# Eight more masked blocks of the squared-score attention read by VectorE and POOL in place of ScalarE

**Trace summary.** How to read it: one execution, slowest core, us unless ns; L and a number is a source line. 1 busy time by engine, 2 the same in 40 slices (tenths; PEclk the granted TensorE clock), 3 DMA queues, 4 the chain that set the end, 5 groups by cost and what they waited for, 6 DMA issues and landing times.

```text
span 875.8 us, 18930 instructions; the slowest of 8 cores (869.1 to 875.8 us)
## 1 busy us (share of the span) xinstructions
PE 716.4 (82%) x5202; PEld 285.3 (33%) x5202; DVE 650.8 (74%) x1200; ACT 585.4 (67%) x952; POOL 465.0 (53%) x687
## 2 busy tenths in 40 slices
PE   1688659789889887983878989999999999999963
PEld 1543223244344344441322333232323232222211
DVE  5657454987886777644689878999999998989214
ACT  0333138888988988971017787887788887877851
POOL 7530545878877875563541607564646654414241
PEclk9869679799999999975559999999999999999985
DMA  8801153230220220002021303012131312100100
GB/s 239 257 3 32 29 103 67 50 56 1 55 55 2 49 50 1 1 1 49 0 53 22 61 2 62 14 33 48 20 61 19 62 19 51 19 13 13 19 6 7
DMA packets 111413, 37.36 MB, mean 43 GB/s; under 512 B 105985, under 2 KB 108178, under 8 KB 111314
## 3 DMA queue, kind: packets, MB, share of 16 engines
q1 hardware_dynamic: 110720, 36.10, 19.7%
q10 hardware_dynamic: 594, 0.05, 0.0%
HBM read 13.07 MB, written 2.10 MB: 17 GB/s over the span
## 4 chain that ended last, share of the span: by engine, by line
PE 53%; DVE 16%; issue 10%; ACT 4%; POOL 4%; DMA 1%; DVEq 0%; ACTq 0%; SPq 0%; POOLq 0%
PE b_p_m L2488 12%; PE b_p_s L2510 8%; DVE d_peaks L2662 6%; PE b_p_o L1405 6%; PE b_p_o L2475 4%; PE b_p_s L1392 3%; DVE b_sq L1585 3%; PE b_p_m L1449 3%; PE b_p_s L2475 2%; PE b_p_m L2475 2%; ACT b_wt L2369 1%; PE b_p_s L2537 1%; PE b_p_o L2582 1%; PE b_p_o L2459 1%; ACT b_wt L1295 1%
## 5 line engine op out<-in xcount | busy, mean ns | idle before, releaser
L2662 DVE TENSOR_REDUCE d_peaks<-b_p_s 128x1 f32<-128x512 f32 x512 | 323.1, 682 | 38.9 <-PE b_p_s L2510 37.4
L2369 ACT ACTIVATE b_wt<-b_p_o 128x512 f32<-128x512 f32 x256 | 146.5, 607 | 21.9 <-PE b_p_o L2475 20.2
L2510 PE MATMUL b_p_s<-b_qkT 64*128 64x512 bf16 x384 | 129.3, 407 | 23.6 <-DVE d_peaks L2662 16.7
L1295 ACT ACTIVATE b_wt<-b_sq 128x2048 f32<-128x2048 f32 (+3 forms) x96 | 140.0, 1486 | 1.7 <-PE b_p_o L1405 1.3
L2488 PE MATMUL b_p_m<-b_wt,b_v_pad 128*32 128x512 f32 x1024 | 136.2, 604 | 1.1 <-ACT b_wt L2369 1.1
L1167 POOL TENSOR_TENSOR b_sq<-b_sq 128x1024 f32<-128x1024 f32 (+1 forms) x64 | 109.9, 1737 | 35.3 <-DVE b_sq L1585 35.3
L1279 ACT ACTIVATE b_sq<-b_p_s 128x1024 f32<-128x1024 f32 (+2 forms) x128 | 93.4, 761 | 43.0 <-PE b_p_s L1392 41.5
L1392 PE MATMUL b_p_s<-b_qkT 64*128 64x512 bf16 (+3 forms) x384 | 66.5, 353 | 34.6 <-DVE b_sq L1585 27.0
L2369 ACT ACTIVATE b_wt<-b_p_m 128x512 f32<-128x512 f32 x128 | 77.3, 604 | 18.6 <-PE b_p_m L2475 15.4
L1405 PE MATMUL b_p_o<-b_wt,b_v_pad 128*32 128x512 f32 (+3 forms) x768 | 89.2, 539 | 0.1
L2369 ACT ACTIVATE b_wt<-b_p_s 128x512 f32<-128x512 f32 x128 | 77.6, 606 | 13.9 <-PE b_p_s L2475 13.3
(11 more groups left out here) (420 smaller groups left out, 1268.4 us busy)
## 6 DMA issues: line engine op xcount, KB each, us to landing
a_w<-in_L_conv_W SPq DMA_DIRECT2D x16, 512.0 KB, 12.8
a_xt<-in_x SPq DMA_DIRECT2D x4, 256.0 KB, 5.6
t<-a_rows SPq DMA_DIRECT2D x4, 256.0 KB, 2.5
b_x_in<-t SPq DMA_DIRECT2D x8, 128.0 KB, 3.2
out<-b_y SPq DMA_DIRECT2D x8, 128.0 KB, 2.3
bc_hankel<-in_pos_ext SPq DMA_DIRECT2D x1, 512.0 KB, 11.2
bias_whole<-in_b_late SPq DMA_DIRECT2D x1, 456.0 KB, 3.8
b_qkT<-b_parts SPq DMA_TRANSPOSE x28, 4.5
```

What stands on the lines that cost most here:

```text
L1295: act.activation(wt[:, to:to + 2, :, 0:m], sq[:, of:of + 2, :, 0:m], ACT.Silu, scale=1.0 / D).then_inc(weighed, 2)
L2369: act.activation(wt[:, (EXPS * o + n) % RING, :], tile(n)[:, :], ACT.Exp, scale=SCALE).then_inc(s_used, 1)
L2510: pe.matmul(free_bank((m, r))[:, :].rearrange("p (j t) -> p j t", t=P), qkT[slot][rows, 0, j, g, :], qkT[slot][rows, 1, half * J // 2:(hal ...
L2662: dve.tensor_reduce(peaks[:, n, r:r + 1], bank((m, r))[:, :], X, ALU.max).then_inc(k_used, 1)
```

**Starting point.**

- time, 3 runs: 880.54 us median (876.93 to 889.26)
- profiled execution: 877.37 us, span of its slowest core 875.8 us
- busy, share of the span: PE 82%, VectorE 74%, ScalarE 67%, POOL 53%
- mean granted TensorE clock, 8 cores: 0.902 to 0.910
- stages of images 7 and 8: about 320 to 388 us

**Reference program.**

```python
q = jax.nn.silu(x @ Wq + bq)
k = jax.nn.silu(x @ Wk + bk)
v = jax.nn.silu(x @ Wv + bv)
...
scores = jnp.einsum('bhnd,bhmd->bhnm', qh, kh) / jnp.sqrt(jnp.float32(hd))
causal = jnp.tril(jnp.ones((S, S), dtype=bool))
scores = jnp.where(causal[None, None], scores * scores, 0.0)
self_attn = jnp.einsum('bhnm,bhmd->bhnd', jax.nn.silu(scores), vh)
```

**Change tried.** In the stages of the last two images (indices 6 and 7), units 4, 5, 10 and 11 move from ScalarE's list to that of VectorE and POOL. Each of them is 256 queries wide and holds two heads, so 128x512 elements. Their ScalarE square becomes a VectorE product with the triangle, and their POOL select a POOL square. The lists become lists by image, and the semaphores' counts are taken from them; the last hunk repeats the same totals.

```diff
@@ -488,6 +488,8 @@
 M_AHEAD = ("sX", "s0", "s1")
 UNREAD_AT = {(B_FIRST, 0): 14, (B_FIRST, 14): 6, (B_FIRST + 1, 10): 18}
 
+MORE_ON_DVE, MORE_ON_DVE_FROM = (4, 5, 10, 11), B - 2
+
 BIAS_PLACE = (2, 4, 8, 10, 14, 16, 20, 22)
 
 NORM_PLACE = {"early": {"total": 9, "centred": 11, "square": 12, "squares": 14, "power": 17, "normalise": 20},
@@ -1072,9 +1074,14 @@
 
         EARLY = 1
 
-        ON_DVE = [n for n in MASKED if UNITS[n][1] % 4 < 2]
-        ON_ACT = [n for n in range(N) if n not in ON_DVE]
-        SELECTED = [n for n in MASKED if n in ON_ACT]
+        BY_DVE = [[n for n in MASKED if UNITS[n][1] % 4 < 2 or (i >= MORE_ON_DVE_FROM and n in MORE_ON_DVE)] for i in range(B)]
+        BY_ACT = [[n for n in range(N) if n not in BY_DVE[i]] for i in range(B)]
+        SELECTED = [[n for n in MASKED if n in BY_ACT[i]] for i in range(B)]
+
+        def count(lists, i, n):
+
+            return sum(len(lists[k]) for k in range(i)) + lists[i].index(n) + 1
+
 
         cleared, parts_cleared = sem("cleared"), sem("parts_cleared")
         x_loaded = [sem(f"x_loaded{k}") for k in range(2)]
@@ -1100,7 +1107,7 @@
         self.scored, self.weighed, self.summed, self.o_copied = scored, weighed, summed, o_copied
         self.dve_read, self.act_squared, self.m_made, self.m_read, self.result_made = (
             dve_read, act_squared, m_made, m_read, result_made)
-        self.units, self.groups, self.on_dve, self.on_act = N, NG, len(ON_DVE), len(ON_ACT)
+        self.units, self.groups, self.on_dve, self.on_act = N, NG, sum(map(len, BY_DVE)), sum(map(len, BY_ACT))
         qkv_ahead = qkv[:, 0, :, :, :]
         xlT_ahead = xlT[:, 0, :, :]
         left_ahead = left[:, :, :, :].rearrange("p a j (h d) -> p (a j h) d", d=D)
@@ -1117,9 +1124,11 @@
 
         def scores_read(i, n):
 
-            if n in ON_DVE:
-                return dve_read, len(ON_DVE) * i + (ON_DVE.index(n) + 1)
-            return act_squared, len(ON_ACT) * i + (ON_ACT.index(n) + 1)
+            if i < 0:
+                return dve_read, 0
+            if n in BY_DVE[i]:
+                return dve_read, count(BY_DVE, i, n)
+            return act_squared, count(BY_ACT, i, n)
 
         def sync(sp):
             sp.dma_start(x_in[:, 0, :, :], image(src, 0)).then_inc(x_loaded[0], 16)
@@ -1161,13 +1170,13 @@
                 q, nx, o, p = st.image("prep"), st.image("next"), st.image("own"), st.image("prev")
 
                 def square_scores(n):
-                    pool.wait_ge(dve_read, len(ON_DVE) * o + (ON_DVE.index(n) + 1))
+                    pool.wait_ge(dve_read, count(BY_DVE, o, n))
                     m = span(n)[1]
                     at = sq[:, n % SQ_RING, :, 0:m]
                     pool.tensor_tensor(at, at, at, ALU.mult).then_inc(pool_squared, 1)
 
                 def select(i, n):
-                    pool.wait_ge(act_squared, len(ON_ACT) * i + (ON_ACT.index(n) + 1))
+                    pool.wait_ge(act_squared, count(BY_ACT, i, n))
                     pool.sem_inc(begun, 1)
                     diag = sq[:, n % SQ_RING, :, 0:P]
                     pool.affine_select(out=diag, in_=diag, compare_op=ALU.is_ge, fill=0.0, base=0,
@@ -1238,14 +1247,14 @@
                             normalise_ahead()
                         if n == 9:
                             spread_ahead()
-                    if "own" in st.on and n - 1 in SELECTED:
+                    if "own" in st.on and n - 1 in SELECTED[o]:
                         select(o, n - 1)
                     if "prep" in st.on and q != EARLY and n == 6:
                         normalise(q)
                     if st.ref == B_FIRST and n == 12:
                         normalise(EARLY)
                         add_x(EARLY)
-                    if "own" in st.on and n - 1 in ON_DVE:
+                    if "own" in st.on and n - 1 in BY_DVE[o]:
                         square_scores(n - 1)
                     if "prep" in st.on:
                         if n == 9 and q != EARLY:
@@ -1283,12 +1292,12 @@
                     if n % 2 == 0:
                         return
                     for k in (n - 1, n):
-                        if k in ON_DVE:
-                            act.wait_ge(pool_squared, len(ON_DVE) * i + (ON_DVE.index(k) + 1))
-                        elif k in SELECTED:
-                            act.wait_ge(selected, len(SELECTED) * i + (SELECTED.index(k) + 1))
+                        if k in BY_DVE[i]:
+                            act.wait_ge(pool_squared, count(BY_DVE, i, k))
+                        elif k in SELECTED[i]:
+                            act.wait_ge(selected, count(SELECTED, i, k))
                         else:
-                            act.wait_ge(act_squared, len(ON_ACT) * i + (ON_ACT.index(k) + 1))
+                            act.wait_ge(act_squared, count(BY_ACT, i, k))
                     wait(act, summed, NG * i + (n // 2 + 1 - RING // 2))
                     m = span(n)[1]
                     to, of = (n - 1) % RING, (n - 1) % SQ_RING
@@ -1314,7 +1323,7 @@
                                    ACT.Silu).then_inc(qkv_made, 1)
 
                 for n in range(N):
-                    if "own" in st.on and n in ON_ACT:
+                    if "own" in st.on and n in BY_ACT[o]:
                         square_scores(n)
                     if "own" in st.on and n >= LAG:
                         weigh(o, n - LAG)
@@ -1798,7 +1807,7 @@
                     ins.then_inc(split_step, 1)
 
                 for n in range(N):
-                    if "own" in st.on and n in ON_DVE:
+                    if "own" in st.on and n in BY_DVE[o]:
                         read_scores(n)
                     if "past" in st.on and n == 1:
                         finish()
@@ -2634,8 +2643,8 @@
                 for a in range(GROUPS):
                     if win.w == FIRST and a == min(DRAIN):
                         pe.wait_ge(kept.masks_made, 2)
-                        pe.wait_ge(silu.dve_read, silu.on_dve * B)
-                        pe.wait_ge(silu.act_squared, silu.on_act * B)
+                        pe.wait_ge(silu.dve_read, silu.on_dve)
+                        pe.wait_ge(silu.act_squared, silu.on_act)
                         pe.wait_ge(silu.o_copied, 2 * B)
                     scores_and_peaks(H * a, 2 * a)
                     for name in misc(K_MISC, a, win.on) + s_misc(win.w, a):
```

**Outcome.** Run time stayed within half a per cent, up by 0.47%.

The changed kernel is slower. Over 22 runs each it takes 883.33 us against 878.94 us (medians); the ratio is 1.0047, with a 95% interval of 1.0033 to 1.0061, which on 879 us is 4.1 us. The forecast was 2 us the other way. The medians are over all executions; ratios, mean clocks and mean spans leave out the few executions in which one die ran at a lower clock throughout.

What follows compares the result with a forecast made beforehand. ScalarE was taken as fullest in image 7, TensorE in image 8; gains of 1.3 and 0.7 us take 2.0 us off the 880.5 us median, giving 878.5, put at 878.0 since the profiled execution took 877.4; range 872.5 to 883 us.

Steps and rivals of the forecast that it cites:

- The costs of the instructions: In images 7 and 8, a VectorE product of 128x512 was estimated at 0.69 us and a POOL square at 1.0 us.
- the 4.8 us taken off ScalarE: Four 600 ns squares leave ScalarE per image; 4.8 us is the most that can return, less than half expected.
- the wait for VectorE's queue: TensorE waited 5.0 us for VectorE's score-bank reads, 2.7 us for ScalarE's; eight reads move to VectorE.
- the relief of ScalarE: Images 7 and 8: ScalarE loses 2.4 us per image, and no engine that gains work passes 28 of 34 us.
- the peak search in image 7: In image 7, blocks 11 and 12 now stand behind VectorE's peak search of the routing; no separate size given.
- the run of four reads: Blocks 5 to 8 come one after another on VectorE and then on POOL; no separate size given.
- 1.3 us won in image 7 and 0.7 in image 8: Gains counted with ScalarE 89% busy in image 7 and TensorE 90% busy in image 8.
- The way to the other side: VectorE's in-order queue holds score banks half a microsecond longer for each of eight blocks: 4 us higher, 884.5 us.
- TensorE clock drop: The last TensorE clock drop could fall elsewhere, moving the time a few microseconds in either direction.

**Why the prediction was wrong.**

**The main cause.** A unit is one block of scores, and TensorE writes the scores of unit n + 2 only when unit n has been read. VectorE works in the order of the program, and at two of the four places the new reads push back other work of VectorE and with it the next reads, for which TensorE waits. In image 8 the reads of units 4 and 5 push three small operations of the token choice out of VectorE's idle time and in between the reads of units 5 and 6; the score matmul of unit 8 starts 11.3 us into the image instead of 9.8, and the TensorE clock falls right behind it. In image 7 the reads of units 10 and 11 push a chain of layer-norm work and with it the reads of units 12 and 13 back, and the score matmul of unit 14 starts 1.3 us later on cores whose clock dips at the same place. With only these two pairs moved the mean span of a core is 876.5 us, as with the whole change (876.6, against 873.9 before), and the time is 1.0023 of before. With only the other two pairs, the same number of blocks, it is 0.9962. With all eight blocks moved, but the three small operations put ahead of the read of unit 4, it is 0.9987 instead of 1.0047: the same work, in another order, gives 5.3 us back (0.0060 of 879 us), and image 8 takes 32.0 us in the mean of the cores instead of 36.2. For image 8 this shows the cause; for image 7, where the order was not mended, it rests on the traces and on the run that changed that image alone (1.0019).

**What was right.** The costs of the instructions: VectorE's product of 128x512 took 692 ns and POOL's square 1042 ns, against 0.69 and 1.0 us estimated, and no engine got full. That ScalarE's time was worth something was right too, but its size was set too low. The prediction took the 4.8 us taken off ScalarE as the most that could come back, and expected less than half. With ScalarE's eight squares cut from 600 to 183 ns, 3.3 us in all, and nothing given to VectorE and POOL, the kernel took 875.7 us, 3.6 us less than before: more than what was taken off.

**The step that failed** is the one that put the wait for VectorE's queue below the relief of ScalarE. The prediction saw that eight bank reads go to the engine TensorE already waited for most, 5.0 us against 2.7, and it named the peak search in image 7 and the run of four reads as places. It then counted 1.3 us won in image 7 and 0.7 in image 8 beside the busy shares of ScalarE and TensorE; its sum has no term for the queue, only a smaller gain. The place it named ahead of the new reads of image 7 cost nothing: behind the peak search, scores 12 and 13 start as before. The work behind the new reads, which it did not look at, cost 1.3 us. In image 8 it did not name the three small operations. In place of the two gains the traces show 0.8 us lost in image 7 and 0.5 us lost in image 8, in the mean of eight cores. A busy share of 24.5 of 34 us for VectorE does not say whether it is free when the bank has to be read. Its timeline does: in image 8 of the kernel before it idled 1.38 us ahead of the read of unit 6, and the two new reads (1.29 us) with the three small operations behind them do not fit in there.

**The way to the other side** that the prediction gave at 884.5 us, VectorE's queue with half a microsecond for each of eight blocks, has the right engine and nearly the right sum (883.3 us measured), but not the right shape, so that the sum is near is luck. With units 4 and 5 of image 7 and units 10 and 11 of image 8 moved and the other two pairs left, image 7 took as long as before (35.8 and 35.6 us) and image 8 2.3 us less.

**The clock.** The prediction named a TensorE clock drop that might fall elsewhere, a few microseconds either way, as scatter. In image 8 it is part of the mechanism. In the first 11.4 us of image 8 TensorE was busy 10.22 us before and 9.30 us with the change, and behind that the granted clock went to 1.2 GHz at 11 to 13 us into the image on seven of eight cores, where it had first done so at 15 to 16 us. On two cores it stayed low for 17 us and the image took 39.0 us; on the one core where the clock held until 21 us it took 34.7. With the three small operations put ahead the clock stayed at 2.4 GHz through image 8 on six cores, and the image took 31.5 us there. Over the traces of all eight kernels, the clock fell at 11 to 13 us on 21 of the 24 cores on which score 8 started at 11.3 us, and on none of the 40 on which it started at 9.8. By the Trainium skill, "TensorE: Matmul & The Clock Gate", Part 1, the gate sets the clock by how busy TensorE has been of late, "activity releases the throttle"; the trace agrees on these 21 cores, 9.30 against 10.22 us of busy time in the 11.4 us. The busy time of that stretch alone does not settle the moment of the fall: one core with the same 9.30 us kept its clock until 21 us, and with the shortened squares, at 9.99 us, the clock first fell at 19.7 to 22.5 us, later than the 15 to 16 us of the kernel before.

**POOL's part.** The last of the three small operations of image 8 took 0.96 us instead of 0.28 on every core, and in image 7 a layer-norm operation (the centring) took 0.97 us on three cores, those whose clock dips at 19 to 20 us, instead of 0.69; both ran beside POOL's new squares, and each lasted as if it had begun 0.14 us before the squares beside it ended (at 362.38 us and 327.93 us in the two timelines). By the Trainium skill, "SBUF — State Buffer", section "SBUF: two separate sides", VectorE and GpSimd share a pair of ports that one of them holds for a whole instruction, an operation of VectorE with two inputs in SBUF against one of GpSimd that reads SBUF. The trace agrees: both operations have both inputs in SBUF, and two others beside the same squares, which do not, the first of the three small operations (c_mine) and a reduction ahead of the centring (b_total), kept their 0.27 and 0.69 us. On the other five cores the centring took 0.69 us with the change and 0.69 to 0.89 before, so it is no part of the loss there. By the timeline this is 0.7 us of the 1.5 us by which unit 6 of image 8 is read later; no run took it out by itself, and with the three operations put ahead it was gone together with their place in the queue (0.28 us again).

**What stays open.** Of the 2.6 us that the traces show between the start of image 7 and the 64th softmax score, 1.3 us stand behind the two images. The first 64 scores of the softmax attention, whose instructions are unchanged, take 53.1 us instead of 52.0 in the mean of the cores, with a further short stretch at 1.2 GHz on six cores (on two before). But they take 52.6 to 53.3 us in all six variants, in the faster ones too, so this is no mark of the loss, and one trace of each kernel does not say whether it belongs to the change. With only the two costly pairs moved, the trace has the late score 8 and the early fall of the clock, and image 8 still takes 35.5 us (before 35.7); what a late read costs there depends on what else moved. Why the clock stayed low for 17 us on two cores and 10 us on others, and held until 21 us on one whose score matmuls had started at the same offsets, was not found out. Image 7 was never run with its layer-norm work ahead of the new reads.

**What to carry to other kernels.**

Before a read of a bank that TensorE waits for goes to another engine, look in that engine's timeline, at that place, for what stands ahead of it and behind it in program order: a busy share says that there is room, and only the timeline says that it is at the right moment. Price each place by itself: here two pairs of blocks gave a ratio of 0.9962, the other two 1.0023, and all four 1.0047, so the parts do not add up. Where a new wait makes TensorE idle just ahead of a dense stretch, look at the granted clock there, since more than the wait can hang on it: here, taking 1.5 us of it away shortened the image by 4.2 us (36.2 to 32.0).

**What the runs showed of the hardware.**

- The same program took from 34.7 to 39.0 us for one image on the eight cores of one execution, with mean granted clocks of 0.85 and 0.63 behind the same cut; its score matmuls started at the same offsets, to 0.1 us, up to where the clock fell.
- The clock fell with no long pause of TensorE ahead of it: in image 8 of the changed kernel it was busy 9.30 of the 11.4 us before, and its longest idle time there was the 1.40 us wait for the score bank. A single wait does not do it everywhere: with the three small operations put ahead, TensorE idled 1.7 us at 16.8 us into the image, and on six of eight cores the clock stayed up through the image.
- A small VectorE operation with both inputs in SBUF (64x128) took 0.96 instead of 0.28 us, and one of 128x512 0.97 instead of 0.69 (on three cores), beside POOL's squares of 1.04 us each.
